# Graph transformer layer, edge stage: the turns of TensorE and ScalarE written out in place of loops

### Which function is being tuned?

```python
q = (h @ Wq).reshape(N, HEADS, DK)
k = (h @ Wk).reshape(N, HEADS, DK)
v = (h @ Wv).reshape(N, HEADS, DV)
scores = jnp.einsum('ehd,ehd->eh', q[edge_dst], k[edge_src]) / jnp.sqrt(jnp.float32(DK))
m = jax.ops.segment_max(scores, edge_dst, num_segments=N)
ex = jnp.exp(scores - m[edge_dst])
denom = jax.ops.segment_sum(ex, edge_dst, num_segments=N)
agg = jax.ops.segment_sum(ex[:, :, None] * v[edge_src], edge_dst, num_segments=N)
attn_out = agg / (denom[:, :, None] + 1e-09)
...
x = x + gnn(xn, src, dst) + mix(xn)      # mix: linear attention over all nodes
x = x + ffn(layernorm(x))                # on the half of the nodes with the largest weight
```

### Which lines change?

On ScalarE and on TensorE the call of `single_turns` becomes a plain Python loop, so the 43 turns that were one loop body are written out, with turn numbers as constants.

```diff
 # ScalarE
-            single_turns(act, turn)
+            for i in range(TURNS + 2):
+                turn(i)
 # TensorE
-            single_turns(pe, turn)
+            for i in range(TURNS + 2):
+                turn(i)
```

### What does the profiler show before the change?

The page is one execution under the profiler, slowest core; times in us unless marked ns, Lnnn a source line. Parts: engine busy times, 40 slices in busy tenths (PEclk is TensorE's granted clock), DMA queues, the critical chain, the costliest instruction groups (busy, mean ns, idle before and its releaser), DMA issues. The chain is left out here.

```text
span 2215.2 us, 34794 instructions
## 1 busy us (share of the span) xinstructions
PE 1811.0 (82%) x6863; PEld 1123.4 (51%) x6864; DVE 1382.6 (62%) x2648; ACT 1089.6 (49%) x2759; POOL 993.6 (45%) x1104
## 2 busy tenths in 40 slices
PE   7999954888788887887887887888788889945997
PEld 3444423555454554554554554555454548833665
DVE  5755435666766776676676666667666767973111
ACT  3444422555555554554555555555555558962221
POOL 3111243555555555555555555555555504422442
PEclk9999977888988999988888899889899899977999
DMA  7555673666666666666666566666666607961110
GB/s 243 188 187 193 209 218 111 180 183 181 194 170 188 186 190 188 187 180 182 178 188 189 168 184 192 182 175 193 180 186 190 180 26 198 242 182 36 57 57 28
DMA packets 215275, 374.91 MB, mean 169 GB/s; under 512 B 33761, under 2 KB 139466, under 8 KB 215162
## 3 DMA queue, kind: packets, MB, share of 16 engines
q0 software_dynamic: 70592, 232.25, 36.6%
q1 hardware_dynamic: 140522, 139.01, 21.1%
q10 hardware_dynamic: 4080, 2.76, 0.4%
HBM read 311.06 MB, written 63.65 MB: 169 GB/s over the span
## 5 line engine op out<-in xcount | busy, mean ns | idle before, releaser
L967 POOL DMA_INDIRECT arena<-kv_rows,source x816 | 784.7, 962 | 700.2 <-PE PACC L1116 463.6
L1096 PE MATMUL PQ<-block_rows,arena 128*128 x1664 | 579.2, 442 | 99.2 <-DVE arena L1254 38.2
L1017 ACT ACTIVATE block_rows<-PACC x832 | 319.9, 385 | 668.7 <-PE PACC L1116 246.0
L1110 PE MATMUL PACC<-arena 128*128 (+1 forms) x1664 | 626.0, 461 | 19.1 <-DVE PACC L1328 8.0
L1096 PEld LDWEIGHTS PQ<-block_rows,arena 128*128 128x128 f32 x1664 | 336.1, 217 | 184.9 <-issue 129.2
L1268 DVE TENSOR_TENSOR arena<-arena,PSM 128x1056 f32<-128x1056 f32 x208 | 259.2, 1247 | 112.8 <-remote 79.7
L1116 PEld LDWEIGHTS PACC<-arena 1*128 1x128 bf16 x832 | 76.1, 92 | 480.8 <-issue 480.8
L1110 PEld LDWEIGHTS PACC<-arena 128*128 128x128 f32 x1664 | 280.8, 207 | 62.6 <-issue 44.7
L1254 DVE TENSOR_TENSOR arena<-PQ,arena 128x1024 f32<-128x1024 f32 x208 | 254.1, 1222 | 53.0 <-issue 24.6
L1116 PE MATMUL PACC<-arena 1*128 1x1 bf16 x832 | 144.0, 173 | 167.0 <-ACT block_rows L1017 152.7
L520 PE MATMUL PP<-w_project,arena 128*128 128x512 f32 x588 | 264.9, 600 | 3.6 <-DVE arena L682 3.6
(11 more groups left out here) (267 smaller groups left out, 2050.1 us busy)
## 6 DMA issues: line engine op xcount, KB each, us to landing
arena<-rel_rows SPq DMA_DIRECT2D x104, 256.0 KB
arena<-kv_rows,source POOLq DMA_INDIRECT x832
kv_rows<-arena SPq DMA_DIRECT2D x49, 260.0 KB
w_project<-chunk_tables SPq DMA_DIRECT2D x52, 132.0 KB
xn_rows<-arena SPq DMA_DIRECT2D x49, 128.5 KB
xn_rows<-arena SPq DMA_DIRECT2D x49, 128.0 KB, 1.9
mix_v_rows<-arena SPq DMA_DIRECT2D x49, 128.0 KB
mix_k_rows<-arena SPq DMA_DIRECT2D x49, 128.0 KB
```

The source lines that it names most:

```text
L967: nc.gpsimd.indirect_dma_start(out=RING[:, u * GROUP + j, :], out_offset=None, in_=m.kv_d[:, :], in_offset=bass.IndirectOffsetOnAxis(ap=m. ...
L1017: nc.scalar.activation(m.QA[:, ds(w // 4, AW)], PA[:, ds(bank(w % 4), AW)], ACT.Copy).then_inc(shut, 1)
L1096: ins = nc.tensor.matmul(PQ[:, q % 2, j * D:(j + 1) * D], OHT[:, q // 2, 4 * (q % 2) + j, :], m.QA[:, ds(start, D)], start=True, stop=True)
L1110: nc.tensor.matmul(PA[:, ds(bank(v % 4), AW)], OH[:, q // 2, 4 * (q % 2) + j, :], m.arena[:, ds(place + (4 * q + j) * KVW + D, AW)], start ...
```

### How long did it take before?

| what | value |
|---|---|
| timed, median of 3 runs (range) | 1880.38 us (1880.2 to 1881.49) |
| the profiled execution, its span | 2215.2 us |
| busy in that span: TensorE, VectorE, ScalarE, GpSimd | 1811.0, 1382.6, 1089.6, 993.6 us |
| mean granted TensorE clock | 0.899 |
| L1110 matmuls, 1664 | 626.0 us busy, 19.1 us idle before |
| L1096 matmuls, 1664 | 579.2 us busy, 99.2 us idle before |
| L1116 marks, 832 | 144.0 us busy, 167.0 us idle before, 152.7 us of it ended by ScalarE's L1017 |

### Did it help?

The edit hardly moved the run time (+0.29%).

The changed kernel takes 1887.24 us (median of 16 runs, 1882.87 to 1890.79) against 1880.68 us before (16 runs, 1877.18 to 1887.07). The ratio is 1.0029, 95% interval 1.0021 to 1.0037: slower by 0.3%.

A forecast was written before the change was run, and what follows sets the result against it. TensorE was taken to set the edge stage's pace, stopped longest by ScalarE's late close; 0.4 x 43 = 17 us of loop cost, partly eaten by idle, was taken as 10 us, giving 1870 us, between 1840 and 1893 us.

The forecast's parts named there:

- The change leaves the matmuls, activations, transfers and waits in their order: Whole edge stage: only two back-edges and the register arithmetic of turn numbers go, for 43 looped turns; straight code is added.
- ScalarE's late close, 4.3 us a turn, stops TensorE longest: Edge stage: TensorE's marks wait for ScalarE's close, late once a turn after 98.7 us idle over 23 times, 4.3 us each.
- widen a gain: Profiled span far above the timed run: if ScalarE's long idle is shorter without a profile, more of the 17 us is kept.
- the loop costs 0.4 us a turn, 17 us: Looped turns: 0.2 us at the edge, about as much in register work inside the turn; 0.4 x 43 = 17 us.
- The gain of 10 us: Whole kernel: the saving taken from the 17 us, partly eaten by ScalarE's idle that ends on its own schedule.
- ScalarE's edge, 0.33 against 0.52 us of idle: Start of a turn: idle before ScalarE's first close, 0.33 us in a written-out turn, 0.52 us in a looped one.
- ScalarE waits for its own program and straight code makes it worse: ScalarE's long idle as program wait: 43 turns lose 34 us, win back 8, giving 1906 us; slower overall had chance 0.25.
- The 0.8 us a turn: ScalarE's long idle: the lengthening by straight code in each turn, 5.13 us against 4.3.

### Why was the prediction wrong?

**The main cause.** With TensorE's turns written out the plain turn is shorter, 22.22 us in place of 22.40 us, but in some turns one transfer comes too late: the first half of the rows of relative positions, which SyncE orders only about 1.3 us before a turn opens and ScalarE needs some 4.5 us after the order. In eight of the 43 turns these rows landed 6.3 to 7.4 us after their order. ScalarE waited 1.9 to 2.9 us for them, its closes slipped, TensorE's marks waited, and the turn took 23.3 to 24.3 us. With that load ordered some 4.8 us earlier, ahead of the load of value rows and no longer behind it, the written-out kernel fell from 1887.2 to 1868.9 us, and the looped one only from 1880.9 to 1876.7 us. Lateness therefore cost 18.4 us written out and 4.2 us looped. The difference, 14.2 us, swallowed the 7.8 us that writing out gains where the rows are in time, and left the kernel 0.3% slower.

**"The change leaves the matmuls, activations, transfers and waits in their order": the step that failed, as it priced the transfers at nothing.** The order did stay. The time at which the rows landed, against the time at which ScalarE came for them, did not: between 700 and 1300 us ScalarE waited 24.5 us for them in the changed kernel, and 8.5 us in the kernel with ScalarE's turns alone written out. The missing term is the 14.2 us above, larger than all that the loops cost.

**That ScalarE's late close, 4.3 us a turn, stops TensorE longest: failed too.** It was read from a trace of 2215.2 us when timed runs took 1880. In two later traces with both loops in place, one of the kernel with the rows ordered earlier (1874.0 us) and one of the kernel with an unused transfer added in each turn (1884.6 us), ScalarE has no such wait, and a plain turn takes 22.4 us, not 28.5. The prediction saw that the span was far above the timed run, and used it only to widen a gain; it should have asked which waits appear once that idle is gone. The rows of relative positions were one. What made the traced execution of the kernel before so long is not known.

**That the loop costs 0.4 us a turn, 17 us: near the right size, but half of it never reached the time.** With the rows in time the looped turn is 0.20 us longer than the written-out one on the mean (22.45 and 22.24 us), while TensorE waits 0.24 us a turn less for VectorE (45.9 and 52.4 us over 27 turns). So the loop holds TensorE some 0.44 us a turn, and about half of that hides behind the waits for VectorE. In those two traces the looped form falls behind ahead of the first two scatters of a turn (0.25 to 0.30 us) and of the first of the last quarter (0.17 us). The program works out addresses from the turn's number there; that this arithmetic is what takes the time is read from the program, as the trace does not list it. Over 43 turns 0.18 us, the difference of two plain turns, is 7.7 us, and the timed runs gave 7.8 us. The gain of 10 us that the prediction took lies near that by luck: it was cut down from 17 us for an idle of ScalarE that these later traces do not have. ScalarE's edge, 0.33 against 0.52 us of idle, was worth nothing: with ScalarE alone written out the ratio was 0.9997 (0.9988 to 1.0005).

**That ScalarE waits for its own program and straight code makes it worse, the way named to slower: wrong engine, wrong wait.** The 0.8 us a turn was one idle of 5.13 us against a mean of 4.3 us whose longest was 5.6 us, so it lay within their spread. With TensorE alone written out the ratio was 1.0040, so the loss comes with TensorE's straight code. Neither engine stood still for its program there: in the changed kernel, from 700 to 1300 us, TensorE has no idle time without a named releaser, and ScalarE 6.4 us of it in 28 pieces of at most 0.2 us. TensorE's program does come in 40 more blocks of 16 KB, 68 packets of 1.11 MB in all. The Trainium skill, page "Runtime: NRT & Kernel Launch", section "Instruction fetch mechanics", says that an engine streams its program in blocks of 16 KiB while it runs. The trace agrees for TensorE; ScalarE's queue moved packets of 8 KB (84 in 0.69 MB). The same section of the Trainium skill says that kernels prefer to be fully unrolled where possible, because a taken branch to a block that is not at hand stalls. Here a loop of one turn cost 0.18 us a turn without a stall, a loop of fourteen turns stalled 4.7 and 4.9 us at its two jumps, and the unrolled form was the slower one until the rows came earlier.

**What stays open.** What makes the rows late: the shorter turn or the added blocks. Rows that were late did not have TensorE's blocks beside them: in the trace of the changed kernel such a block was under way together with the rows in 13 of the 43 turns, and the rows took 5.4 us to land there against 5.2 us in the other 30, which hold seven of the eight long turns. That speaks against blocks that slow the rows directly, not against a less direct way. Written out with the loop's pace put back by idle semaphore steps, the kernel took 1884.2 us (ratio 1.0014, 1.0004 to 1.0025) with the blocks still fetched, and its traced execution had one long turn in place of eight. That speaks for the pace, but weakly: this traced execution was the shortest of ten, the changed kernel's (1889.29 us) was above its median, and the paced kernel did not come down to the time before. One unused 16 KB transfer a turn added to the looped kernel cost 0.20% (0.11 to 0.29), but its order also held ScalarE's queue 1.05 us a turn, so it gives no price for the blocks. With the rows ordered earlier the 68 blocks are still fetched, and writing out keeps its whole gain, 7.8 us; what blocks cost by themselves is not shown. That the eight long turns stand multiples of three apart, as the buffers of gathered rows do, is not explained.

### What carries over to other kernels?

Before an engine is made faster, look for the transfers that are ordered at the start of a turn and used soon after. Here such a load had no slack, and a turn that was 0.18 us shorter cost more in late turns than it won in plain ones. The order in one queue, a load standing behind another load's wait, was worth 18 us with the turns written out, and the unrolling 8 once the rows were in time. And where a profiled span is far above the timed one, as 2215 us against 1880 us here, do not take its waits for those of the timed runs.

### What did the runs show of the hardware?

- TensorE's queue of program blocks moved 28 packets in the whole kernel with the loop of one turn and 68 with the turns written out. The loop of one turn shows no stall at its edge, and costs 0.18 us a turn. A body of fourteen turns stalled 4.73 and 4.94 us at its jumps.
- Four semaphore increments a turn that nobody waits for, put on TensorE's queue, brought the plain turn from 22.22 to about 22.4 us.
- The load of the first half of the rows (256 KB) took 4.7 us to land in one turn and 6.8 us in the next, ordered 1.2 and 1.3 us ahead of the turn, on the same queue and beside the same gathers.
- The order of one 16 KB transfer held ScalarE's queue for 1.05 us.
